# Masked attention stage: the next stage's key parts, the mask cast and half of the query split move to other places

**Profile.** How to read it: one execution, slowest core, us unless ns; L and a number is a source line. 1 busy time by engine, 2 the same in 40 slices (tenths; PEclk the granted TensorE clock), 3 DMA queues, 4 the chain that set the end, 5 groups by cost and what they waited for, 6 DMA issues and landing times. The chain is left out here.

```text
span 793.7 us, 13974 instructions
## 1 busy us (share of the span) xinstructions
PE 562.8 (71%) x5523; PEld 309.6 (39%) x5532; DVE 527.8 (66%) x1041; ACT 335.3 (42%) x553; POOL 192.8 (24%) x280
## 2 busy tenths in 40 slices
PE   5899987766493267666754576659996779778664
PEld 2265554443232234424233334343334434434423
DVE  4889968785778467688300056747666787589477
ACT  3145652474666224536223223644332136324435
POOL 1885641211013412010200002100664321111020
PEclk9889989788696597975555577979998999999785
DMA  9500122200001241000400023000000553040000
GB/s 356 227 0 1 42 67 69 42 9 0 0 1 40 66 89 24 7 2 0 107 2 2 2 55 58 8 1 0 0 1 0 128 119 85 15 93 11 2 0 27
DMA packets 34896, 34.93 MB, mean 44 GB/s; under 512 B 16656, under 2 KB 30608, under 8 KB 34192
## 3 DMA queue, kind: packets, MB, share of 16 engines
q1 hardware_dynamic: 29360, 29.06, 13.7%
q10 hardware_dynamic: 5472, 4.98, 3.0%
HBM read 11.56 MB, written 0.52 MB: 15 GB/s over the span
## 5 line engine op out<-in xcount | busy, mean ns | idle before, releaser
L971 DVE TENSOR_REDUCE stack_max<-psum 128x8 f32<-128x1024 f32 x80 | 94.8, 1214 | 25.4 <-PE psum L657 25.2
L813 ACT ACTIVATE probsT<-psum 128x1024 f32<-128x1024 f32 x64 | 65.6, 1025 | 41.0 <-PE psum L693 22.1
L2168 PE MATMUL psum<-scratch,weights_L 128*32 128x8 f32 x1016 | 37.7, 212 | 37.0 <-ACT scratch L2210 37.0
L893 POOL CAST peak_parts<-stack_max 128x16 bf16<-128x16 f32 x40 | 7.9, 198 | 229.1 <-DVE stack_max L971 229.1
L358 PE MATMUL psum<-ident 128*128 128x512 bf16 x246 | 58.6, 394 | 5.7 <-PEq L2130 1.9
L2371 PE MATMUL psum<-normedT_padded,weights_L 128*128 128x512 f32 x128 | 61.2, 621 | 0.1
L2136 DVE TENSOR_TENSOR residual<-residual,psum 128x1024 f32<-128x1024 f32 x1 | 1.2, 1221 | 77.2 <-PE psum L2181 77.2
L2210 ACT ACTIVATE scratch<-psum 128x8 f32<-128x8 f32 x128 | 22.8, 178 | 58.8 <-PE psum L2168 56.1
L693 PE MATMUL psum<-scratch 64*128 64x128 bf16 x640 | 35.4, 236 | 16.9 <-ACT probsT L813 13.1
L2168 PEld LDWEIGHTS psum<-scratch,weights_L 128*32 128x32 f32 x1016 | 25.7, 141 | 53.4 <-ACT scratch L2210 50.3
L377 POOL TENSOR_TENSOR residual<-residual,weights_L 128x1024 f32<-128x1024 f32 x7 | 15.9, 2269 | 123.0 <-DVE normed L322 85.3
(11 more groups left out here) (372 smaller groups left out, 1260.8 us busy)
## 6 DMA issues: line engine op xcount, KB each, us to landing
scratch<-scratch SPq DMA_DIRECT2D x46, 128.0 KB, 3.7
scratch<-scratch ACTq DMA_DIRECT2D x38, 128.0 KB, 4.1
scratch<-scratch SPq DMA_DIRECT2D x18, 256.0 KB, 3.3
weights_L<-in_L SPq DMA_DIRECT2D x1, 3160.0 KB, 19.5
weights_L<-in_L SPq DMA_DIRECT2D x1, 2561.0 KB, 25.1
weights_L<-in_L SPq DMA_DIRECT2D x1, 1958.0 KB, 13.6
weights_L<-in_L SPq DMA_DIRECT2D x1, 1476.0 KB, 6.8
scratch<-ternary_L SPq DMA_DIRECT2D x5, 256.0 KB, 3.5
```

The source lines that it names most:

```text
L813: act.activation(flat(probsT[:, heads]), banks(4, 2) if bias is None else flat(biased_scores[:, heads]), ACT.Exp, scale=scale if bias is N ...
L971: vec.tensor_reduce(out, psum[:, 2 * h:2 * h + 2, :].rearrange("p t (i k) -> p t i k", k=T), AXIS_X, ALU.max).then_inc(half_max, 1)
L2168: last = pe.matmul(banks(2, 2)[32 * j:32 * j + 32, t * B:(t + 1) * B], W("L2", "wh", 32 * j, 32), states[:, t - 1], start=False, stop=True ...
```

**Old kernel.**

| What | Before |
|---|---|
| median of 3 runs | 790.85 us |
| profiled execution, its time and its span | 795.44 us, 793.7 us |
| busy in the span: TensorE, VectorE, ScalarE, GpSimd | 562.8, 527.8, 335.3, 192.8 us |
| masked stage: first layer-norm statistics to last normalised batch | 613.45 to 680.57 us |
| masked stage: last value of the next stage taken by VectorE | 630.55 us |
| GpSimd's work on the next stage's keys (four operations) | 629.11 to 635.65 us |
| first matmul of the scores starts, first maximum starts | 632.73 us, 636.89 us |
| table load of the exponential on ScalarE | 639.43 us, takes 1.28 us |
| steady state of the loop, from maximum to maximum of a batch (655.24 to 659.72) | 4.48 us |

**Reference program.**

```python
x = x + _L3_attn_ref(_layernorm(x, axis=-1), L3_attn_Wq, L3_attn_Wk, L3_attn_Wv, L3_attn_Wo)
x = x + _L3_xattn_ref(_layernorm(x, axis=-1), ctx_1024, ctx_1024, L3_xattn_Wq, L3_xattn_bq, L3_xattn_Wk, ...)
...
def _L3_attn_ref(x, Wq, Wk, Wv, Wo):          # 16 heads of 8
    Q = split_heads(jnp.einsum('btc,dc->btd', x, Wq))
    K = split_heads(jnp.einsum('btc,dc->btd', x, Wk))
    V = split_heads(jnp.einsum('btc,dc->btd', x, Wv))
    scores = jnp.einsum('bhqd,bhkd->bhqk', Q, K) * scale
    scores = jnp.where(mask[None, None], scores, -jnp.inf)   # 32 wide band, and every 64th column, causal
    attn = jax.nn.softmax(scores, axis=-1)
    out = jnp.einsum('bhqk,bhkd->bhqd', attn, V)
    ...
def _L3_xattn_ref(query, key, value, ...):
    K = (key @ Wk + bk).reshape(B, Tk, H, hd).transpose(0, 2, 1, 3)   # key is the context
```

**Modification.**

`mask16` is cast ahead of the first half's query parts. The four operations of GpSimd on the next stage's keys, which stood ahead of its loop over the batches, now stand behind `split` of batches 0, 2, 4 and 5. The query split is parted: the mid and low parts of the second half are made behind the two maxima of batch 0 in place of ahead of them. The copies of the second half's keys are issued ahead of those of the second half's queries; before, they alternated. The other attention stages keep their order.

```diff
--- before.py
+++ after.py
@@ -523,8 +523,8 @@
                       *(["bias16"] if bias is not None else []), "qrest0", "qmid0", "qlow0", "qhigh1", "qrest1", "qmid1", "qlow1", "clear",
                       *(["moved", "p0", "p1", "p2", "p3", "p4", "pclip", "p", "pinv", "vclip",
                          "z", "peak", "less0", "less1"] if prepare else [])] if early else
-                      [*LN["first"], "qrest0", "qmid0", "qlow0", "krest", "kmid", *made, "ahead_k", "ahead_v0", "ahead_v1",
-                       "mask16", "qhigh1", "qrest1", "qmid1", "qlow1", "clear"]),
+                      [*LN["first"], "mask16", "qrest0", "qmid0", "qlow0", "krest", "kmid", *made, "ahead_k", "ahead_v0",
+                       "ahead_v1", "qhigh1", "qrest1", "clear", "qmid1", "qlow1"]),
                  pool=[*([] if early else ["klow"]), *(["bias"] if ob is not None else []),
                        *([] if early else ["ahead_rest"])])
 
@@ -571,11 +571,15 @@
 
             def stack_copies(queue, query_slots, key_slots):
 
-                for h in range(2):
+                for m in range(PARTS):
+                    stack_queries_of(queue, m, 0, query_slots)
+                    if not early:
+                        stack_keys_of(queue, m, 0, key_slots)
+                if not early:
                     for m in range(PARTS):
-                        stack_queries_of(queue, m, h, query_slots)
-                        if not early:
-                            stack_keys_of(queue, m, h, key_slots)
+                        stack_keys_of(queue, m, 1, key_slots)
+                for m in range(PARTS):
+                    stack_queries_of(queue, m, 1, query_slots)
 
             with nc.Block() as block:
                 @block.sync
@@ -871,13 +875,6 @@
                     pool.wait_ge(loaded["L0_rest" if pack == "L0" else pack], 16)
                     if ob is not None:
                         add_bias(pool, ob)
-                    if not early:
-                        pool.wait_ge(vec_done, V.after("ahead_k"))
-                        high_ahead(pool, "L3")
-                        rest_ahead(pool, "L3")
-                        pool.wait_ge(pool_done, G.after("ahead_rest"))
-                        pool.tensor_copy(ahead["L3"]["parts"][1], flat(ahead["L3"]["full"])).then_inc(parts_ahead, 1)
-                        low_ahead(pool, "L3")
 
                     def peak_parts_of(m):
                         return peak_parts[:].rearrange("p (t c) -> p t c", t=2)[:, :, HH * m:HH * m + HH]
@@ -900,6 +897,16 @@
 
                     for b in range(B):
                         split(b)
+                        if not early and b == 0:
+                            pool.wait_ge(vec_done, V.after("ahead_k"))
+                            high_ahead(pool, "L3")
+                        elif not early and b == 2:
+                            rest_ahead(pool, "L3")
+                        elif not early and b == 4:
+                            pool.wait_ge(pool_done, G.after("ahead_rest"))
+                            pool.tensor_copy(ahead["L3"]["parts"][1], flat(ahead["L3"]["full"])).then_inc(parts_ahead, 1)
+                        elif not early and b == 5:
+                            low_ahead(pool, "L3")
 
                 @block.vector
                 def _(vec):
@@ -909,9 +916,9 @@
                         vec.wait_ge(vec_done, V.after("krest"))
                         vec.tensor_copy(key_parts[:, 1], key_rest).then_inc(vec_done, V.step("kmid"))
 
-                    def query_parts_steps(h):
-                        high, mid, low = (half(query_parts[:, m], h) for m in range(PARTS))
-                        left = half(query_rest, h)
+                    def query_high_steps(h):
+
+                        high, left = half(query_parts[:, 0], h), half(query_rest, h)
                         if h:
                             vec.wait_ge(pe_done, P.after("q1"))
                             if q_b is None:
@@ -923,6 +930,9 @@
                         else:
                             vec.wait_ge(act_done, A.after("qhigh0"))
                         rest(vec, left, by_batch(6 + h), q_b, high).then_inc(vec_done, V.step(f"qrest{h}"))
+
+                    def query_low_steps(h):
+                        mid, low, left = half(query_parts[:, 1], h), half(query_parts[:, 2], h), half(query_rest, h)
                         vec.wait_ge(vec_done, V.after(f"qrest{h}"))
                         vec.tensor_copy(mid, left).then_inc(vec_done, V.step(f"qmid{h}"))
                         vec.wait_ge(vec_done, V.after(f"qmid{h}"))
@@ -1084,14 +1094,17 @@
                         vec.wait_ge(loaded[pack], 16)
                         vec.tensor_scalar(bias16, bias, 1.0 / scale, None, ALU.mult).then_inc(
                             vec_done, V.step("bias16"))
-                    query_parts_steps(0)
+                    if mask is not None:
+                        vec.tensor_copy(mask16[:], mask).then_inc(vec_done, V.step("mask16"))
+                    query_high_steps(0)
+                    query_low_steps(0)
                     if not early:
                         key_parts_steps()
-                    if not early:
                         take_values()
                         take_ahead()
-                        vec.tensor_copy(mask16[:], mask).then_inc(vec_done, V.step("mask16"))
-                    query_parts_steps(1)
+                    query_high_steps(1)
+                    if early:
+                        query_low_steps(1)
                     vec.memset(bank(6, 2 * T), 0.0).then_inc(vec_done, V.step("clear"))
                     if prepare:
                         weights_and_phases()
@@ -1099,6 +1112,8 @@
                     for b in range(2):
                         largest(b, 0)
                         largest(b, 1)
+                        if b == 0 and not early:
+                            query_low_steps(1)
                     for b in range(B):
                         more = b + 3 < B
                         if bias is not None:
```

**After the run.** The kernel now needs 0.59% more time.

The changed kernel takes 796.80 us (median of 11 runs), the kernel before, run beside it, 792.39 us (median of 11): a ratio of 1.0059, 95% interval 1.0034 to 1.0085. It is slower by 2.7 to 6.7 us. The profiled execution took 796.28 us, its span is 794.5 us.

A forecast was written before the change was run, and what follows sets the result against it. Start of the masked stage's loop taken as bound by VectorE, after the change by the DMA; 2.35 - 0.6 - 0.2, about 1.6 us gained, gave 789.2 us, range 786.9 to 791.6.

The forecast's parts named there:

- The start of the loop: Masked stage, batch 0: first maximum waits for the DMA, not VectorE's stretched casts, and comes 3.2 us earlier.
- the earlier key copies: Start of the masked stage's loop: may put off the first scores by some tenths, 0.2 us in the sum.
- What arrives of it: First peaks, behind ScalarE's query copies and table load: copied at about 639.1 in place of 641.45, 2.35 us left.
- The first subtraction in the loop: Ahead of batch 3's split: a 2.12 us GpSimd subtraction makes it 0.6 us late, and TensorE waits for it.
- The last subtraction in the loop: GpSimd in the masked stage's loop: one of the other three operations, said to fit into waits, with no loss counted.
- The strongest way to the other side: GpSimd's two subtractions stretch VectorE's mask-keeping step in the loop, 1.5 us each; gain eaten, about 792.5 us.

**Why the prediction was wrong.**

The main cause of the measured outcome (4.4 us slower, ratio 1.0059): in the loop, GpSimd's two long subtractions for the next stage's keys and VectorE's mask-keeping step (the smaller of exponentials and mask, two operands from on-chip memory) hold each other up, and cost the masked stage 4.0 us. With both subtractions put where neither meets that step, the stage took 66.24 us in place of 71.14, and the kernel 0.9990 of the time before (0.9964 to 1.0016). Of these 4.9 us, 3.97 lie in the two stretches with the collisions. The other 0.93 us lies ahead of both, where the two kernels run the same instructions: TensorE's clock was low there for 6.3 us in the one execution and for 3.6 in the other. Times into the stage count from its first layer-norm statistics.

- **The start of the loop: right.** The prediction had the first maximum wait for the DMA and no longer for VectorE's stretched casts, 3.2 us earlier. It came 3.07 us earlier in the stage, the mask cast took 0.22 us and the mid cast 0.42. The first scores came 0.12 us later, where 0.2 us had been allowed for the earlier key copies.
- **What arrives of it: wrong.** It had 2.35 us left after ScalarE's copies and table load. The first peaks did come 2.1 us earlier (25.88 us into the stage, 28.00 before), but at batch 3's maxima nothing was left (33.96 against 33.91 us). TensorE waited 0.76 and 1.49 us around the first peaks and then ran at a granted clock of 0.51 from 638 to 645 us; before the change such a stretch was 3.5 us long and fell on other products. The prediction took every duration of TensorE over unchanged. Nine products whose results nobody uses, put into those waits of the changed kernel, kept the clock up and brought batch 3's maxima from 33.96 to 31.74 us, 2.2 us ahead of the kernel before; with the two subtractions out of the way as well, they brought them from 33.03 to 31.80 us.
- **The first subtraction in the loop: mis-sized.** It was to make the split of batch 3 0.6 us late, and no more. The split did start 0.57 us late, but then one of its casts of 16 columns took 1.25 us in place of 0.20, as it came 0.02 us behind VectorE's mask-keeping step. TensorE waited 2.25 us, fell to a granted clock of 0.58, and the stretch from batch 3's maxima to batch 5's grew from 7.88 to 10.93 us: 1.6 us of it was there when TensorE turned batch 3's peaks, the rest, 1.46 us, came with the slower products behind. In the kernel with only GpSimd's operations moved, where the clock stayed up behind a like collision, the stretch was 9.19 us. With that subtraction alone moved behind the split of batch 3 and behind the mask-keeping step, the stretch was 7.88 us again.
- **The last subtraction in the loop: missed.** The prediction said that the other operations fit into waits. They fit into GpSimd's waits, but during the last subtraction VectorE was at the mask-keeping step: 2.24 us in place of 1.22, and 0.9 us on the stage. With that subtraction alone moved behind batch 7's split, the step took 1.21 us, and the last part of the stage 25.33 us as before.
- **The strongest way to the other side was the right one**, with too small a chance (0.04 for slower by over 0.5%). It named the mask-keeping step, at 1.5 us for each subtraction; the two cost 3.05 and 0.92 us. Its 792.5 us still fell short, as it left the 2.35 us of the start in the sum and nothing of them arrived. The casts that GpSimd had stretched before the change were the evidence for it, and a step on two on-chip operands belonged to the same suspicion. What it did not see is that VectorE's step holds up GpSimd as well.

The traces tell the two kinds of VectorE work apart: three maxima, which read TensorE's result banks, took 3.57 us together while the first subtraction ran, as before the change, but the mask-keeping step took 2.24 us in place of 1.22 beside the last one. The Trainium skill, "SBUF — State Buffer", section "Who interferes with whom", has VectorE and GpSimd share one pair of ports that one instruction holds to its end; a VectorE instruction with two inputs in SBUF contends with a GpSimd instruction that reads SBUF, a reduction does not, and whoever issues first wins. The trace agrees, in both directions: 1.25 us for GpSimd's cast behind VectorE, 2.24 us for VectorE's step behind GpSimd.

The later query parts and the changed order of copies were no loss by themselves: with GpSimd's operations put back ahead of its loop and all the rest as changed, the stage took 66.19 us. GpSimd's move by itself took 66.08 us in its fastest execution, with both collisions in it, as the start gained 3.3 us and the clock stayed up behind the first collision; over ten executions that kernel took 1.0009 of the time before (0.9981 to 1.0038). Together they took 71.14 us, as nothing of the start's gain was there to pay for the collisions. The trace suggests why: ScalarE's table load now stands behind the later query copies, so TensorE waited 0.76 and 1.49 us around the first peaks in place of 0.25 and 0.98, and its clock fell. The copies were not tested alone.

The Trainium skill, "TensorE: Matmul & The Clock Gate", section "Part 1: The HAM clock gate", has activity release a throttle between 1.2 and 2.4 GHz. The traces agree as to the levels (granted clock 0.51 and 1.00 over whole stretches), and waits of TensorE came ahead of each fall (0.76 and 1.49 us, 2.25 us, and 3.58 us before the change).

**What to carry to other kernels.**

A wait of GpSimd is free room only if VectorE is then busy with work that does not stretch beside GpSimd, as the maxima here: before moving a long GpSimd operation into a loop, list what VectorE runs in that stretch, and take two-input steps on on-chip memory for a collision in both directions. A small GpSimd step on the critical path can lose more than the long one takes: the subtraction took 2.13 us, and the late and held-up split behind it cost 3.05 us with the slower clock. When a change makes an engine's wait longer or moves it ahead of TensorE's dense work, don't carry TensorE's old durations over; read the granted clock behind similar waits.

**What the runs showed of the hardware that was not expected.**

- A GpSimd cast of 16 columns took 1.25 us in place of 0.20 when it started 0.02 us behind a VectorE step of 1.22 us. In the kernel with only GpSimd's operations moved, it was another small step of the same split that was held, a subtraction of 1.13 us in place of 0.22.
- TensorE fell to a granted clock of 0.51 or 0.58 behind waits of 0.76 and 1.49 us, and of 2.25 us, between dense stretches; and behind a wait of 1.97 us once it fell and once it did not. Filling the waits gave back 1.2 us at the start of the loop in one kernel and 2.2 us in another; after the first collision the slower products cost 1.4 to 1.5 us.
- Behind the same waits of 0.76 and 1.49 us, and the same instructions, TensorE's clock was low for 3.6 us in one execution and for 6.3 us in another, and the batch behind came 0.9 us later.
